# Scores issued one unit ahead in the units before the first step

**Trace summary.** How to read it: one execution, slowest core, us unless ns; L and a number is a source line. 1 busy time by engine, 2 the same in 40 slices (tenths; PEclk the granted TensorE clock), 3 DMA queues, 4 the chain that set the end, 5 groups by cost and what they waited for, 6 DMA issues and landing times.

```text
span 570.9 us, 16875 instructions
## 1 busy us (share of the span) xinstructions
PE 542.7 (95%) x5097; PEld 486.6 (85%) x5097; DVE 404.2 (71%) x2628; ACT 334.9 (59%) x1492; POOL 13.8 (2%) x40
## 2 busy tenths in 40 slices
PE   7988769999999999999999999999999999999996
PEld 4876658988999899998999899989998878788975
DVE  2555546777777777777777777777776776677764
ACT  3454335666677667776777677767775655334433
POOL 0240100000000000000000000000000000000000
PEclk9999999999999999999999999999999999999999
DMA  6475430112222222221222222222222200000000
GB/s 192 122 215 143 138 112 1 60 63 81 79 80 80 80 67 87 79 86 44 84 85 84 65 80 80 80 80 81 80 80 80 79 2 2 6 2 6 11 6 14
DMA packets 44192, 41.36 MB, mean 72 GB/s; under 512 B 5692, under 2 KB 43848, under 8 KB 43976
## 3 DMA queue, kind: packets, MB, share of 16 engines
q1 hardware_dynamic: 43520, 38.65, 22.9%
q10 hardware_dynamic: 584, 1.64, 0.9%
HBM read 20.95 MB, written 19.33 MB: 71 GB/s over the span
## 4 chain that ended last, share of the span: by engine, by line
PE 80%; issue 8%; DVE 6%; ACT 4%; DMA 1%; SPq 0%; DVEq 0%; ACTq 0%
PE bank L389 73%; PE bank L502 5%; ACT p_sb L810 2%; DMA relT<-in_L_attn_rel_emb 1%; DVE sg L1049 1%; PE bank L658 1%; DVE pt_sb L965 1%; DVE rinv L957 1%; ACT pt_sb L759 1%; DVE ffnT L1006 0%; DVE x1T L970 0%; PE bank L407 0%; DVE nmax L952 0%; DVE e_sb L223 0%; DVE p_sb L959 0%
## 5 line engine op out<-in xcount | busy, mean ns | idle before, releaser
L389 PEld LDWEIGHTS bank<-b,uw 128*128 128x128 bf16 x1280 | 68.4, 97 | 36.4 <-ACT hh L904 12.8
L389 PE MATMUL bank<-pt_sb,y_nat 128*128 128x128 f32 x512 | 88.7, 296 | 10.3 <-DVE pt_sb L965 10.3
L894 ACT ACTIVATE trz<-bank 128x4 f32<-128x4 f32 x256 | 44.4, 174 | 88.6 <-PE bank L389 86.6
L389 PE MATMUL bank<-g,u 128*128 128x4 f32 x512 | 94.0, 254 | 0.0
L389 PE MATMUL bank<-hist,u 128*128 128x4 f32 x510 | 92.4, 252 | 0.0
L389 PE MATMUL bank<-yT,qp 128*128 128x256 f32 x256 | 85.1, 414 | 0.0
L389 PEld LDWEIGHTS bank<-q,uc 128*128 128x128 f32 x512 | 76.3, 188 | 9.0 <-DVE q L1073 5.7
L904 ACT ACTIVATE hh<-bank 128x4 f32<-128x4 f32 x256 | 44.4, 174 | 64.2 <-PE bank L389 63.0
L389 PEld LDWEIGHTS bank<-pt_sb,y_nat 128*128 128x128 f32 x512 | 67.4, 192 | 16.6 <-DVE pt_sb L965 16.4
L389 PE MATMUL bank<-q,uc 128*128 128x4 f32 x512 | 79.7, 226 | 1.9 <-DVE q L1073 0.4
L389 PE MATMUL bank<-b,uw 128*128 128x60 f16 x1280 | 77.0, 190 | 3.5 <-issue 3.5
(11 more groups left out here) (150 smaller groups left out, 922.7 us busy)
## 6 DMA issues: line engine op xcount, KB each, us to landing
skew<-e_sb SPq DMA_DIRECT2D x32, 574.0 KB, 3.4
pos<-skew SPq DMA_DIRECT2D x128, 128.0 KB, 2.7
wkv_sb<-in_L_attn_Wkv ACTq DMA_DIRECT2D x1, 1024.0 KB, 8.9
x_nat<-in_x SPq DMA_DIRECT2D x1, 512.0 KB, 4.7
wq_sb<-in_L_attn_Wq ACTq DMA_DIRECT2D x1, 512.0 KB, 6.8
wo_sb<-in_L_attn_Wo SPq DMA_DIRECT2D x1, 512.0 KB, 3.6
out<-y_out SPq DMA_DIRECT2D x8, 64.0 KB, 1.9
ffn_nat<-in_L_ffn_w_gate SPq DMA_DIRECT2D x1, 256.0 KB
```

The source lines that it names most:

```text
L389: return pe.matmul(o, w_, x_, start=start, stop=stop, skip_group_check=True)
L894: act.activation(trz[:, now, 0, :], pre(0, c, k), ACT.Tanh, scale=0.5).then_inc(tr_ok, 1)
```

**Starting point.**

| | before |
|---|---|
| time, median of 3 runs | 573.61 us (573.51 to 574.22) |
| profiled execution | 572.69 us |
| span of the profile | 570.9 us |
| TensorE busy | 542.7 us (95%) |
| VectorE busy | 404.2 us (71%) |
| ScalarE busy | 334.9 us (59%) |
| granted TensorE clock, whole span | 1.0 |

**Computes.**

```python
y = gelu(x @ W.T + fc_bias + (x @ v / 128) @ u.T / 16 + cond)   # u = v = side input
q, k, v = y @ Wq, *split(y @ Wkv)                # 16 heads of 64
attn = softmax((q k^T + q . rel_emb[clip(i - j, -64, 64) + 64]) * 64 ** -0.5)
x = x + (attn @ v) @ Wo + bo
# a GRU over 256 time steps: step t needs h of step t - 1
z = sigmoid(x_t W_z + h U_z + cond C_z + b_z);  r = sigmoid(x_t W_r + h U_r + cond C_r + b_r)
h = (1 - z) * h + z * tanh(x_t W + (r * h) U + cond C + b)
# top-1 of 8 experts over the GRU's outputs, hidden size 64
x = x + (u * silu(g)) @ w_down[e].T
```

**Patch.** In the loop over the lead, the scores of unit 0 are issued ahead of the loop, and iteration n issues the scores of unit n + 1 in place of those of unit n. So the scores of a unit stand one iteration earlier, ahead of the transposes of two units before. Banks, waits inside the called functions and the number of instructions stay.

```diff
--- before.py
+++ after.py
@@ -562,8 +562,10 @@
             pe.wait_ge(job_dve, 11)
             pe.wait_ge(far_ok, 1)
 
+            scores(0)
             for n in range(LEAD):
-                scores(n)
+                if n + 1 < LEAD:
+                    scores(n + 1)
                 if n == LEAD - 1:
                     pe.wait_ge(u_ok, 4)
                     pe.wait_ge(pt_ok, LEAD - 2)
```

**After the run.** New time over old: 0.9744, so faster.

The changed kernel takes 559.48 us (median of ten runs, 573.91 us before; ratio 0.9744, 95% interval 0.9728 to 0.9761). Two of the ten runs were slow (596.23 and 601.53 us, granted clock 0.92 and 0.91, against 0.99 and more in the others), and every ratio and interval here leaves such runs out. The profiled execution took 558.24 us. The prediction was 559.5 us.

The account below looks back on a forecast made before the run. Before: a ring through TensorE and VectorE, 2.45 us a unit; after: TensorE's work or a shorter ring. Savings 2.4 + 6.2 + 6.0 = 14.6 us, about 14 after fill and end: 559.5 us, 8 in 10 between 556.5 and 563.5.

Parts of the forecast that it names:

- The ring: Units ahead of the first step: sum, copy to pt_sb, values, transposes, projection, scores, next sum; 2.45 us a unit.
- The word "issue": Profile's label for VectorE's 1.23 us idle ahead of each sum; forecast read it as waiting for scores, 11.0 us in ten units.
- The rival: Sum's idle time is its own cost and stays; 2.45 us a unit kept, about 576 us; chance of slower 0.01.
- the order that it called needless: On TensorE, scores stand behind the transposes although they need nothing from them; the change takes them out of the ring.
- two bounds: Limits left per lead unit: TensorE's own work, 1.73 us with prep and 1.30 without; a shorter ring, about 1.4 us.
- a shorter ring: In the lead units: copy, reciprocal, scaling, transposes, copy again; about 1.4 us, 1.45 taken for the last six units.
- The three groups of units: Four units before projections 2.2 to 1.6 us, next ten 2.45 to 1.83, last six 2.45 to 1.45; saving 2.4, 6.2, 6.0.
- fill and end: The pipeline's fill and its end give back some of the 14.6 us, leaving about 14 us.

**Why the prediction was right.**

**The ring.** The 22 units ahead of the first GRU step pass between two engines: TensorE makes a unit's scores, VectorE adds the relative term (the sum), and later TensorE transposes the result, VectorE copies it to `pt_sb`, and TensorE makes the values and projects them. The prediction said that a unit took 2.45 us because scores stood behind another unit's values, transposes and projection on TensorE while VectorE's next sum waited for them. This is the main cause of the measured gain of 2.6%: issuing the scores one unit ahead, at the front of the iteration, takes 15.4 us from the stretch between the sums of units 0 and 21 (48.41 to 33.02 us). With the scores moved for the last six units alone, those six gave 6.0 us and the others nothing. With the scores matmul issued twice, the old order lost 9.1 us, 0.43 us a unit, though TensorE was idle for 1.70 of 11.54 us in four units with prep (the products made for later units, one in each of the first 16 units).

**The word "issue".** VectorE's 1.23 us ahead of each sum had no releaser in the profile, and the prediction read it as a wait for the scores because each sum starts as its scores end. With the scores ahead of the projection only, it fell to 1.00 us and the unit to 2.23 us, by the projection's 0.22 us. The rival, a cost of the sum itself that keeps the period at 2.45 us, is ruled out by this.

**The way out of the ring, said too loosely.** The prediction listed the values in the ring, but the order that it called needless was scores behind transposes. They had to leave the values behind as well: with the scores between values and transposes every unit took 2.01 us, and the kernel 565.4 us, not 559.5. The ring is then sum, copy of pt_sb, values, scores, sum. Of these 15.4 us, 8.2 us come from passing transposes and projection (with the fill at the start), and 7.2 us from passing the values.

**What limits it now.** The forecast had two bounds: TensorE's own work, 1.73 us a unit with prep (1.83 us with 0.1 for VectorE's moves of `e` and `qp`), and a shorter ring of about 1.45 us without. With prep a unit takes 1.77 us, and with the scores doubled in the new order it takes 2.19 us: 0.42 us for 0.43 us of added work, as when TensorE is the limit. The profile's 7.08 us busy of 7.08 in four units would not show it by itself, since the kernel with the scores between values and transposes has 8.04 of 8.04 at 2.01 us a unit, for the same work. The moves cost nothing in the steady units: VectorE runs late at every fourth sum (2.72 us) and catches up (1.15 us) while TensorE goes on. Without prep copies come every 1.45 us, the number of the forecast, and the doubled scores cost 0.30 us of their 0.43. Which ring gives the 1.45 us is open. The forecast's runs from the copy through reciprocal, scaling and transposes; the scaled p_sb is ready at 63.51 us in the trace of after and the transposes start at 63.66. Another runs from the copy through the values to the transposes, which follow them in TensorE's order: copy at 62.63, values at 63.12, transposes at 63.66, next copy at 64.08, also 1.45 us. No run told the two apart.

**The sizes.** The three groups of units were forecast at 2.4, 6.2 and 6.0 us and gave 2.57, 7.35 and 5.04 us. The split between the last two is off at least in part because VectorE's delay from its last move (2.73 us to the next sum) falls into the last six; together they are 12.4 us against 12.2. The start gave 0.43 us more between the sums of units 0 and 1, which was not forecast.

**What was lost behind the units.** The forecast took off 0.6 us for fill and end and let the steps keep their time. The fill cost nothing. From the last unit's sum to the first state write the changed kernel takes 0.3 us more, the 256 steps take 474.3 us against 474.1, and the end lost 0.6 us, where the granted clock was 0.55 for the last eight matmuls (1.77 us in place of 1.16). So 1.1 us went where 0.6 was taken off, and the span up to the last unit's sum shrank by 15.6 us where 14.6 was forecast. That the time came within 0.1 us of the forecast is luck, since these two errors partly cancel. The drop of the clock is not shown to be the change's doing: with the scores doubled in the same new order the clock stayed at 1.00 to the end.

The Trainium skill, "PSUM — Partial Sum Buffer", section "Engine vs sequencer instructions", says that matmuls start and complete in program order and that VectorE's queue is a strict FIFO. The traces agree: the scores, which by the kernel's waits were ready to run, started only behind the transposes (61.65 us behind 61.21 us in the trace of before). Three placements gave the period of what stood ahead of them in the ring, 2.45, 2.23 and 2.01 us, and the fourth, outside it, 1.45 to 1.77 us.

**What to carry to other kernels.**

Where two engines wait for each other in every round, write the round down as a ring of durations and ask which member needs nothing from the one ahead of it: an instruction that only stands behind another in an engine's order is in the ring as much as one that waits for it. Move it ahead of the first instruction that waits for the other engine, not only ahead of the last; halfway (behind the values) gave 8.2 of 15.4 us. Then look for the next limit, here TensorE's own work at 1.77 us a unit, since that ends the gain, and test it by adding work, not by the busy share alone.

The same question asked of VectorE finds a second such member, which no run moved. In the trace of before the transposes of the row at 61.21 us end at 61.59 us, VectorE is idle until 62.29, and their copy starts only at 62.64, behind the sum of another unit that it does not need. Putting the copy ahead of the sum would open the ring from the other side; what that gives is not measured.

**What the runs showed of the hardware beyond the forecast.**

Near the end of the changed kernel the granted clock fell to a mean of 0.55 in the last 4 us, after stretches in which TensorE was busy about 1.1 of 2 us. In the trace of before it stayed at 1.00 after 1.13 and 1.05 us of 2 us. In the last 3.6 to 4.9 us of the other traces it was 1.00 with the scores doubled in the new order, 1.00 with them ahead of the projection, 0.92 with them doubled in the old order, 0.57 with them early for the last six units only, and 0.50 with them between values and transposes. So the same work in the same order of the units met either clock, and 0.6 us at the end of a kernel like this is not to be read as an effect of an edit made 480 us earlier.

The busy time of TensorE in a window is no measure of what it could still take. The same four units' work filled 8.04 of 8.04 us in one order and 7.08 of 7.08 us in another, at a granted clock of 1.00 in both.
